# A two-layer graph network on one core: the second list's tile data moved to the middle of the attention loop, and the chunks of layer norm 2 interleaved differently

## The edit

In the attention loop the second list's tile data are made between iterations 27 and 33 in place of 47 and 54, and ScalarE counts for two borders in each of the iterations 1 to 24 where it counted for one in each of 1 to 46. In layer norm 2 VectorE adds the residual of chunk n, then makes the factors of chunk n - 1, and only then the statistics of chunk n; ScalarE asks for the root of a chunk just ahead of its activation; the last chunk's activation is ten multiply-adds and three maxima on VectorE.

```diff
--- before.py
+++ after.py
@@ -72,7 +72,7 @@
     NT = -(-((E + NB * (P - 1)) // P) // TPI) * TPI
     NTP = NT + TPI
     GROUPS = NT // P + 1
-    LATE = 8
+    SECOND = 27
     RING = 64
     ROWS = NCOL
     ROUND = RING // GRP
@@ -102,8 +102,10 @@
     CHUNKS = [(b, b + PER) for b in range(0, NS, PER)]
     ROW_PARTS = [(0, 1), (1, FIRST_ROWS + 1), (FIRST_ROWS + 1, GROUPS)]
     assert NS == 5 * PER and PER == 2 * UNIT
+    LAST_TURNS = [(max(b0, CHUNKS[-1][0]), b1) for b0, b1 in TURN4 if b1 > CHUNKS[-1][0]]
     BACK = P * NCOL // LANE
-    assert ROWS % RING == 0 and RING == TPI * GPI and RING - SAME >= TPI and ITERS - LATE < NB == ITERS - LATE + 2
+    assert ROWS % RING == 0 and RING == TPI * GPI and RING - SAME >= TPI
+    assert NB == 2 * (SECOND - 3) + 1 and NS // 2 + 1 < SECOND and SECOND + 7 < ITERS
 
     ctx = ExitStack()
     with ctx:
@@ -284,6 +286,7 @@
         s_stat = sem("inverse_roots0")
         s_act0 = sem("activations0_chunk")
         s_act = [sem("activations0"), sem("activations1")]
+        s_act_last = sem("activations1_last_chunk")
         s_xh = sem("residual0_added")
         s_ln1 = sem("logarithms_made")
         s_mish = sem("tanh_made")
@@ -722,17 +725,17 @@
             lay_out(0, 0, load_slots(0, GRP), True)
             attention(0, True)
             list_rows_to_float()
-            with act.Fori(1, ITERS - LATE) as i:
+            with act.Fori(1, SECOND - 2) as i:
                 attention(i, False)
-                count_one(i - 1)
+                count_one(i * 2 - 2)
+                count_one(i * 2 - 1)
+            attention(SECOND - 2, False)
+            count_one(NB - 1)
+            attention(SECOND - 1, False)
             keep_partners(0)
-            attention(ITERS - LATE, False)
-            count_one(NB - 3)
-            count_one(NB - 2)
+            attention(SECOND, False)
             keep_partners(1)
-            attention(ITERS - LATE + 1, False)
-            count_one(NB - 1)
-            with act.Fori(ITERS - LATE + 2, ITERS - 1) as i:
+            with act.Fori(SECOND + 1, ITERS - 1) as i:
                 attention(i, False)
             attention(ITERS - 1, False, True)
             act.wait_ge(s_partner1, 2)
@@ -774,12 +777,11 @@
             act.wait_ge(s_list1, 16)
             kept_t = kept_u = 0
             root_of1(0)
-            root_of1(1)
             activate1(0)
             for n, (b0, b1) in enumerate(CHUNKS):
+                if n + 1 < len(CHUNKS):
+                    root_of1(n + 1)
                 if n + 2 < len(CHUNKS):
-                    root_of1(n + 2)
-                if n + 1 < len(CHUNKS):
                     activate1(n + 1)
                 while kept_t < len(TURN4) and TURN4[kept_t][1] <= b1:
                     keep_turned4(kept_t)
@@ -1019,7 +1021,7 @@
             turn_hot(1, 1)
             queries(0, load_buckets(LEAD, GRP), 0)
             attention(0, True)
-            with pe.Fori(1, ITERS - LATE) as i:
+            with pe.Fori(1, SECOND) as i:
                 attention(i, False)
             def turn_list_rows(n):
 
@@ -1033,15 +1035,15 @@
                 mm.then_inc(s_lrowT, 1)
 
             turn_list_rows(0)
-            attention(ITERS - 8, False)
+            attention(SECOND, False)
             turn_list_rows(1)
-            attention(ITERS - 7, False)
+            attention(SECOND + 1, False)
             pe.wait_ge(s_partner1, 2)
             pe.wait_ge(s_counts1, NB)
             counts_of(1)
-            attention(ITERS - 6, False)
+            attention(SECOND + 2, False)
             columns_of(1)
-            attention(ITERS - 5, False)
+            attention(SECOND + 3, False)
             pe.wait_ge(s_begun[0], 1)
             side = slice(SIDE, SIDE + NB)
             nc.tensor.matmul(psE[:, 0:HT], ones[side, :], begun[1][side, 0:HT], start=True, stop=True)
@@ -1049,21 +1051,24 @@
                 mm = nc.tensor.matmul(psE[:, HT + g:HT + g + 1], begun[1][side, g * P:(g + 1) * P],
                                       cols[side, 1:2], start=True, stop=True)
             mm.then_inc(s_tile[0], 1)
-            attention(ITERS - 4, False)
+            attention(SECOND + 4, False)
             pe.wait_ge(s_kept, 1)
             nc.tensor.matmul(psE[:, 0:HT], ones[side, :], begun[1][side, HT:NTP], start=True, stop=True
                              ).then_inc(s_tile[0], 1)
             for m in range(2):
-                attention(ITERS - 3 + m, False)
+                attention(SECOND + 5 + m, False)
                 pe.wait_ge(s_kept, 2 + m)
                 nc.tensor.matmul(psE[:, 0:HT], shift_w[side, :], begun[1][side, m * HT:(m + 1) * HT], start=True, stop=True
                                  ).then_inc(s_tile[0], 1)
-            attention(ITERS - 1, False)
+            with pe.Fori(SECOND + 7, ITERS) as i:
+                attention(i, False)
 
             def turn4(t):
 
                 b0, b1 = TURN4[t]
-                pe.wait_ge(s_act[1], (b1 - 1) // PER + 1)
+                pe.wait_ge(s_act[1], min((b1 - 1) // PER + 1, len(CHUNKS) - 1))
+                if b1 > CHUNKS[-1][0]:
+                    pe.wait_ge(s_act_last, t + 1 - (len(TURN4) - len(LAST_TURNS)))
                 if t >= 2:
                     pe.wait_ge(s_t4k, t - 1)
                 for b in range(b0, b1):
@@ -1541,23 +1546,22 @@
                 attention(i, False)
                 residual(i * 2 - 2)
                 residual(i * 2 - 1)
-            with dve.Fori(NS // 2 + 1, ITERS - LATE) as i:
+            with dve.Fori(NS // 2 + 1, SECOND + 2) as i:
                 attention(i, False)
-            attention(ITERS - 8, False)
-            attention(ITERS - 7, False)
             shared_rows(1)
-            attention(ITERS - 6, False)
+            attention(SECOND + 2, False)
             dve.wait_ge(s_xh, NS)
             buckets_begun(1)
-            attention(ITERS - 5, False)
+            attention(SECOND + 3, False)
             tile_data1(0)
-            attention(ITERS - 4, False)
+            attention(SECOND + 4, False)
             tile_data1(1)
             for m in range(2):
-                attention(ITERS - 3 + m, False)
+                attention(SECOND + 5 + m, False)
                 dve.wait_ge(s_tile[0], m + 3)
                 tile_slots(1, m, psE, s_kept)
-            attention(ITERS - 1, False)
+            with dve.Fori(SECOND + 7, ITERS) as i:
+                attention(i, False)
             last = NT // GRP - 1
             buckets = load_buckets(tile_b0, NT, 2 * GRP)
             add_parts(0, buckets[0:GRP], MSG, (last - 1) % 2, last - 1)
@@ -1574,16 +1578,20 @@
             v.link(nc.vector.reciprocal(weights, weights))
             dve.wait_ge(s_degroot, 1)
             nc.vector.reciprocal(dinv[:], root[:]).then_inc(s_dinv, 1)
-            def residual_and_stats(n):
-
-                b0, b1 = CHUNKS[n]
-                cut = slice(b0, b1)
+            def add_residual(n):
+
+                cut = slice(*CHUNKS[n])
                 v.link(nc.vector.tensor_tensor(
                     T1[:, cut, :].rearrange("p b (h d) -> p b h d", h=HEADS),
                     sums[:, cut, 0:D].rearrange("p b (h d) -> p b h d", h=HEADS),
                     weights[:, cut, :].rearrange("p b (h a) -> p b h a", a=1).to_broadcast([P, PER, HEADS, DH]),
                     ALU.mult))
                 v.link(nc.vector.tensor_tensor(X[:, cut, :], X[:, cut, :], T1[:, cut, :], ALU.add))
+
+            def statistics(n):
+
+                b0, b1 = CHUNKS[n]
+                cut = slice(b0, b1)
                 for b in range(b0, b1):
                     ins = nc.vector.bn_stats(stats[:, b, :], X[:, b, :])
                 v.link(ins)
@@ -1605,11 +1613,20 @@
                                                op0=ALU.mult, op1=ALU.mult).then_inc(s_scale1, 1)
 
             dve.wait_ge(s_dinv, 1)
-            for n in range(len(CHUNKS) + 1):
-                if n < len(CHUNKS):
-                    residual_and_stats(n)
+            for n in range(len(CHUNKS)):
+                add_residual(n)
                 if n >= 1:
                     scale_and_shift(n - 1)
+                statistics(n)
+            scale_and_shift(len(CHUNKS) - 1)
+
+            dve.wait_ge(s_scale1, len(CHUNKS))
+            for b in range(*CHUNKS[-1]):
+                ins = nc.vector.tensor_scalar(H[:, b, :], X[:, b, :], scale_n[:, b:b + 1], shift_n[:, b:b + 1],
+                                              ALU.mult, ALU.add)
+            v.link(ins)
+            for b0, b1 in LAST_TURNS:
+                nc.vector.tensor_scalar(H[:, b0:b1, :], H[:, b0:b1, :], 0.0, None, ALU.max).then_inc(s_act_last, 1)
             for u in range(EARLY_G, NS // UNIT):
                 dve.wait_ge(s_gmm, (u + 1) * UNIT)
                 nc.vector.tensor_copy(G[:, u * UNIT:(u + 1) * UNIT, :].rearrange("p b d -> p (b d)"),
```

## What the kernel has to compute

```python
# x: 6250 x 96 f32; src, dst: 106,250 edges sorted by dst (100,000 drawn ones both ways, and a loop per node)
h = relu(layernorm(x))
q = (h[src] @ qW); k = (h[dst] @ kW); v = (h[dst] @ vW)            # 4 heads of 24
exp_s = exp(clip(sum(q * k, per head), -10, 10))
norms = segment_sum(exp_s, src)[src]
x = x + h + segment_sum(exp_s / (norms + 1e-8) * v, src)
h = relu(layernorm(x))
deg = segment_sum(1, dst) + 1                                      # another loop per node
g = h @ W_gcn
agg = segment_sum(g[src'] / sqrt(deg[src'] * deg[dst']), dst')
x = x + h + mish(agg + b_gcn + h @ W_lin + b_lin)
```

## Where the time went without the edit

| what | value |
|---|---|
| time before, median of 3 | 2485.0 us (2482.73 to 2486.61) |
| profiled execution: time, its span | 2483.21 us, 2481.4 us |
| mean granted TensorE clock | 0.607 |
| busy: PE, DVE, ACT, POOL | 58%, 65%, 34%, 64% |
| L488, first layer's gathers | 832, 948 ns each, 249.8 us idle "issue" before them in all |
| L504, second layer's gathers | 832, 947 ns each, 251.7 us idle "issue" in all; landing 2.4 us |
| chain that ended last | POOL 48%, issue 25%, DVE 14%, PE 4%, ACT 4% |

### Profiler output for the unedited kernel

One profiled execution on the slowest core, in us unless ns is written; L12 is line 12 of the kernel. 1 busy time (PEld: TensorE's weight loads), 2 busy tenths in 40 slices (PEclk: granted clock), 3 DMA queues, 4 the chain that ended last, 5 costly groups with the idle time before them and its releaser, 6 DMA issues.

```text
span 2481.4 us, 44909 instructions
## 1 busy us (share of the span) xinstructions
PE 1444.2 (58%) x7701; PEld 1278.5 (52%) x7702; DVE 1611.8 (65%) x6539; ACT 852.1 (34%) x2796; POOL 1597.7 (64%) x1695
## 2 busy tenths in 40 slices
PE   0255687777777787878674645555545544444441
PEld 0133576777777777768664544444444433333331
DVE  9999788888888788788778444444444434334435
ACT  8742355555555555555444300000000000000003
POOL 0000677777777777777771377777777777777772
PEclk9966567666766666676766555555555555555555
DMA  2011322222222222222220211111111111111112
GB/s 58 8 40 46 90 79 78 79 78 79 78 79 78 79 78 79 79 78 80 79 80 23 58 40 39 39 39 39 39 39 39 39 39 40 39 40 40 39 40 52
DMA packets 91720, 140.59 MB, mean 57 GB/s; under 512 B 41200, under 2 KB 64112, under 8 KB 91664
## 3 DMA queue, kind: packets, MB, share of 16 engines
q0 software_dynamic: 67120, 124.14, 18.8%
q1 hardware_dynamic: 23552, 14.73, 2.0%
q10 hardware_dynamic: 992, 1.14, 0.1%
HBM read 128.85 MB, written 11.05 MB: 56 GB/s over the span
## 4 chain that ended last, share of the span: by engine, by line
POOL 48%; issue 25%; DVE 14%; PE 4%; ACT 4%; DMA 2%; ACTq 1%; DVEq 1%; POOLq 0%; SPq 0%
POOL arena L504 24%; POOL arena L488 23%; DVE arena L1215 4%; DVE arena L1216 4%; DVE sums L1453 1%; DMA arena<-g_table,idx_ring 1%; PE psC L1125 1%; ACT arena L659 1%; DMA arena<-kv_table,partner 1%; PE psC L1011 1%; PE psB L1084 1%; ACT arena L542 0%; PE psB L981 0%; ACTq L653 0%; ACT src_i L703 0%
## 5 line engine op out<-in xcount | busy, mean ns | idle before, releaser
L504 POOL DMA_INDIRECT arena<-g_table,idx_ring x832 | 788.2, 947 | 331.2 <-issue 251.7
L488 POOL DMA_INDIRECT arena<-kv_table,partner x832 | 788.4, 948 | 253.5 <-issue 249.8
L1125 PE MATMUL psC<-arena,hot 128*128 x1760 | 441.8, 433 | 444.6 <-SPq L431 328.1
L1453 DVE TENSOR_TENSOR sums<-sums,psC 128x100 f32 (+1 forms) x1760 | 442.1, 251 | 358.4 <-PE psC L1125 262.5
L1125 PEld LDWEIGHTS psC<-arena,hot 128*128 128x128 f32 x1760 | 391.4, 328 | 499.2 <-issue 499.2
L1011 PE MATMUL psC<-dst_i,hot 128*128 128x100 f32 x1760 | 364.1, 372 | 127.1 <-DVE dst_i L1524 126.6
L981 PE MATMUL psB<-Q,hotT 128*128 x1768 | 367.2, 376 | 53.1 <-DVE src_i L1488 47.4
L1011 PEld LDWEIGHTS psC<-dst_i,hot 128*128 128x128 f32 x1760 | 318.8, 272 | 149.6 <-issue 124.9
L981 PEld LDWEIGHTS psB<-Q,hotT 128*128 128x128 f32 x1768 | 336.8, 283 | 70.8 <-issue 69.9
L586 ACT COPY idx_ring<-pair 128x4 int32 (+1 forms) x208 | 39.9, 193 | 967.1 <-DMA arena<-g_table,idx_ring 967.1
L659 ACT COPY arena<-arena 128x192 f32 x880 | 244.1, 348 | 149.0 <-issue 64.9
(11 more groups left out here) (222 smaller groups left out, 1487.7 us busy)
## 6 DMA issues: line engine op xcount, KB each, us to landing
arena<-kv_table,partner POOLq DMA_INDIRECT x832
arena<-g_table,idx_ring POOLq DMA_INDIRECT x832, 2.4
kv_table<-hot SPq DMA_DIRECT2D x10, 480.0 KB, 2.9
g_table<-arena SPq DMA_DIRECT2D x10, 240.0 KB, 2.3
out_x<-arena SPq DMA_DIRECT2D x4, 480.0 KB
list<-pair ACTq DMA_DIRECT2D x1, 832.0 KB, 3.4
rows<-list SPq DMA_DIRECT2D x1, 768.0 KB, 4.8
list<-arena SPq DMA_DIRECT2D x2, 208.0 KB
```

The lines of the kernel that those rows point to most:

```text
L488: nc.gpsimd.indirect_dma_start(out=kv_ring[:, n % RING, :], out_offset=None, in_=table, in_offset=bass.IndirectOffsetOnAxis(ap=partner[:, ...
L504: nc.gpsimd.indirect_dma_start(out=ring[:, n, :], out_offset=None, in_=table, in_offset=bass.IndirectOffsetOnAxis(ap=idx_ring[:, n % TPI:n ...
L1125: mm = nc.tensor.matmul(psC[p][:, j * D:(j + 1) * D], hot[:, g, j, :], row, start=True, stop=True)
L1453: nc.vector.tensor_tensor(at, at, psC[p][:, j * width:(j + 1) * width], ALU.add).then_inc(s_add[k], 1)
```

## On the chip

Change in run time: -0.54%.

The changed kernel takes 2469.55 us (median of 6 runs, 2466.65 to 2475.12) against 2483.15 us before (median of 6, 2481.9 to 2486.61): a ratio of 0.9946, 95% interval 0.9931 to 0.9961. That is 13.6 us less; 27.5 us had been forecast, with a time of 2452 to 2468 us as the range. The profiled execution took 2474.4 us, near the top of its six runs, with a span of 2472.6 us against 2481.4.

A forecast was written before the change was run, and what follows sets the result against it. GpSimd's gathers were taken to bound attention up to about 1197 us, the tile data's backlog after it. 24 us there plus 4 in the layer norm, off 2485.0, gave 2457 (stated as 2457.5), range 2452 to 2468 us.

The forecast's parts named there:

- The place of the gain: End of the attention loop: tile data after 1197 us leaves a 24.0 us backlog, which moving it earlier would save.
- The ring: Attention loop: the ring lets GpSimd run on until the loop is about eight groups (some 38 us) late, so gathers shouldn't stop.
- The order of the layer norm: Layer norm: factors of chunk 0 begin where its neighbour's statistics began, 1352.03 in place of 1354.64, 2.6 us earlier.
- The doubled counting: Attention loop: two counts an iteration lie on ScalarE, which mostly waits there; no cost was put on them.
- The prediction's own way to the other side: Loop up to iteration 25: two counts and two residuals exceed 18.9 us, GpSimd stalls at the ring; 2491 us with 30 us stall.
- The loop without counts: Attention loop: VectorE needs 16.2 us an iteration plus some 1.1 us at its start, 17.3 together, winning back 1.6 us each.
- the backlog of the moved tile data: Iterations 27 to 33: the same 24.0 us backlog arises there, repaid by 21 iterations winning 1.6 us each (33 us).
- forecast of 4 us: Layer norm: 2.6 us from earlier factors and 1.4 us from ScalarE's lost last activation, counted as 4 us less.
- the 2.6 us at the first activation: Layer norm: the share gained because chunk 0's factors begin ahead of its neighbour's statistics, 2.6 us earlier.
- the 1.4 us for ScalarE's last activation: Layer norm: ScalarE loses its last activation of 3.69 us, on whose place TensorE waits; 1.4 us more gained.

## Looking back

### Why the prediction was wrong

**The main cause.** The change gave 13.6 us where 27.5 were forecast, because two of ScalarE's counts in one iteration make the attention loop slower than the gathers that feed it. An iteration takes 17.7 us of the loop's own work without a count, 18.4 us with one and 19.7 us with two, and the gathers feed one in 18.9 us. So the loop was 19.0 us behind the kernel before when iteration 26 began, ahead of any tile data. The tile data in the middle added 18.1 us to that (37.1 at iteration 34), and the 20 iterations left could not repay both. With 24 of the 49 counts made ahead of the loop, in 34 us in which ScalarE had nothing to do, the kernel took 2460.76 us, 24.6 us less than the kernel before in the same series (a ratio of 0.9901 in place of 0.9946), and the last group was copied at 1312.80 us in place of 1324.70, waiting for its gather at last.

**What held.** The place of the gain: before the change the loop fell behind the gathers only after 1197 us, through the tile data between the last iterations, and ended some 24 us later than the gathers let it. The ring: the gathers did not stop for the tile data in the middle, the last one ended at 1309.06 us against 1307.9. The order of the layer norm: its first activation began 2.6 us sooner, as counted.

**The step that failed.** "The doubled counting lies on ScalarE, which mostly waits there": the forecast put the doubled counting at nothing. ScalarE was indeed idle for some 40% of the loop (270.04 us busy of 450 in the changed kernel, 254.21 before). But its idle time is not where the counts stand. They come at the border of two iterations, together with 1.03 us of register loading in its queue, ahead of an exponential for which VectorE's message product waits. In the changed kernel that product waited for ScalarE's exponential 22 times between 300 and 750 us, 12.9 us in all, and 6 times, 1.1 us in all, before. That is only the visible part; the whole price is in the period of the loop. One count adds 18.36 - 17.74 = 0.6 us to it and still leaves it under the gathers' 18.9; the second adds 19.69 - 18.36 = 1.3 us, about the distance at which two counts follow each other (1.28 us). Putting the doubled counts alone into the kernel before, with the tile data left at the end, reproduced the lag (18.5 us at iteration 25) and at 17.8 to 17.9 us an iteration repaid it by iteration 47, so that the time stayed at 2485.11 us: a ratio of 1.0000.

**The prediction's own way to the other side.** It had named a loop of over 18.9 us with two counts and two residual additions and expected the harm from gathers that stall at the ring. The first half came true, the stall did not: the late loop alone cost the gain. That the counts and not VectorE's residual additions (0.42 us an iteration) did it is shown by the run with 24 counts ahead of the loop, which kept the additions where they were and lost the lag. With one count the additions added next to nothing to an iteration (18.40 us with them, 18.36 without); whether they have a part in the 1.3 us of the second count is not shown, as no kernel here has two counts without them. (Its sum for that case, 2491 us, leaves out its own 4 us for the layer norm; with them it is 2487.)

**Two smaller terms.** The loop without counts was put at 17.3 us, from four groups of 4.04 us, read in the last iteration, and 1.1 us at the border. In the middle of the loop two groups are 4.13 to 4.3 us apart, and an iteration takes 17.74 us. So a backlog is repaid at 1.2 us an iteration, not at 1.6 us: from iteration 34 to 46 the lag fell from 37.1 to 22.6 us. And the backlog of the moved tile data was 18.1 us, less than the 24.0 us counted, which helped: with 1.2 us an iteration and no lag from the counts it was just repaid, as the kernel with the counts ahead shows.

**The arithmetic that would have told.** The loop's own work is 55 iterations of 17.7 us, the tile data, and the counts, and the counts are not one sum wherever they stand: 24 iterations with two take 24 x 1.95 = 47 us, while 48 iterations with one take 48 x 0.62 = 30 us (estimates from the periods above). Moving work earlier only wins the time in which the loop had stood waiting for gathers; in the changed kernel that waiting was used up from iteration 5 on. The gathers leave 18.9 - 17.7 = 1.2 us an iteration: one count fits into it, two do not.

**The layer norm.** Its forecast of 4 us was met in size: alone it gave 4.3 us, with an interval of 2.0 to 7.7. Of the forecast's two terms the 2.6 us at the first activation are shown; the 1.4 us for ScalarE's last activation, moved to VectorE, were not measured apart. Ahead of its last seven turns of products TensorE waits for ScalarE in both orders; it went on 35.2 us after the reciprocal of the weights in all three profiled kernels with the new order and 36.8 us after it in all three with the old one: 1.6 us sooner. What follows depends on TensorE's speed, so the agreement of 4 and 4.3 is in part luck. The whole stage, from that reciprocal to the second layer's first gather, took 50.5, 54.1 and 56.4 us with the new order and 53.6, 54.6 and 57.8 us with the old. In the pair of the change it looked longer, 56.4 us against 54.6. TensorE did its last products at 1.86 us for eight (1.2 GHz, granted clock 0.50) where before the last ones took 1.03 to 1.09 us (2.4 GHz, 0.74 on average over the last 21 us), after nearly the same work with nearly the same gaps. "TensorE: Matmul & The Clock Gate" of the Trainium skill, in "Part 1: The HAM clock gate", has a gate with just these two levels that recent activity opens, over a window that runs freely of the kernel; the two kinds of durations in these rows agree with its levels. What made the grants fall differently in these two executions was not tried. Eight timed runs of the layer norm part alone, 2477.16 to 2485.83 us, settle its sign, and a single profile would not have.

### What to carry to other kernels

Before moving work into a loop that another engine feeds, compare the loop's own period, with the work in it, to the feeder's pace: here 17.7 us without a count, 18.4 with one and 19.7 with two, against 18.9 us. That an engine is 40% idle does not make its additions free; what counts is whether an addition stands between two engines' hand-overs, and how much of it the wait at that place still hides: here part of the first count, and nothing of the second. Work that needs nothing of the loop is better put where its engine has a long wait (34 us ahead of the loop). How long the backlog of a stall lasts is the stall divided by the slack of an iteration, 18 / 1.2 = 15 iterations here; the kernel with the counts ahead waited for its gathers again 17 iterations after the tile data.

### What the runs showed of the hardware

- A count of 1.03 us costs more than its row: the instruction that reads the accumulator takes 0.19 us more, and two counts that wait for each other stand 553.66 - 552.38 = 1.28 us apart in the loop. In the loop's period one count showed as 0.6 us and a second as 1.3 us.
- "Perfetto Trace Analysis" of the Trainium skill, in "Identifying the Most-Contended Engine", takes the engine with the highest occupancy for the bottleneck. In the changed kernel's stretch of 300 to 750 us VectorE was busy 79% (357.54 us), GpSimd 76% (340.91 us) and ScalarE 60% (270.04 us), and what set the period was a chain through VectorE and ScalarE. Relieving ScalarE, the least busy of the three, of 24 counts took some 11 us off the kernel, so here the measurement decides against going by occupancy alone; relieving VectorE was not tried.
- TensorE's products for the same eight matmuls took 1.03 or 1.86 us in the same stage of different executions; six runs of the changed kernel spread over 8.5 us, those of the kernel before over 4.7 us. Whether TensorE's durations made that spread is not shown.
